# Time-mix weights folded ahead of a two-quarter pipeline, three decision trees in one stage, and state bounds from ScalarE's sums of squares

### What is the reference?

```python
# block 0: a state space scan with clipped states, 16 states for each channel
delta = softplus(x @ Wd + bd); Bm = x @ WB + bB; Cm = x @ WC + bC; A = -exp(A_log)
def step(h, inps):
    bar_A = exp(minimum(d_t[:, :, None] * A, 2.0))
    bar_B = clip(d_t[:, :, None] * B_t[:, None, :], -2.0, 2.0)
    h = clip(bar_A * h + bar_B * x_t[:, :, None], -100.0, 100.0)
    y = sum(h * C_t[:, None, :], axis=-1) + x_t * D_param
# block 2: xx is x moved by one token; dconv is a causal convolution with decaying weights
k = einsum('btc,dc->btd', x * time_mix_k + xx * (1 - time_mix_k), Wk)   # v and r likewise
sr = sigmoid(r); kc = exp(minimum(k, 60.0)); kv = kc * v
out = (sr * dconv(kv) / (dconv(kc) + 1e-8)) @ Wo.T
# block 3: three networks q, k, v, each a tree of depth 4 that picks one of 16 leaves
for _ in range(4):
    score = einsum('nd,nd->n', xf, node_w[cur]) + node_b[cur]
    cur = 2 * cur + 1 + (score >= 0)
sel = one_hot(cur - 15, 16)
hidden = relu(einsum('nd,ldh->lnh', xf, w1) + b1) * sel
out = einsum('lnh,lho->no', hidden, w2) + sel @ b2
```

### What does the change do?

In the state space scan the largest state of each unit is no longer taken by VectorE's reduction: ScalarE squares the unit's states and adds them up, and the limit that the sums are held to is 0.999 times 100 squared. In the time mix the weights are scaled once by the mix and by one minus it, and a projection is two products that add up in PSUM, of x and of x read one column earlier; buffers are doubled, and the projection, the clamp and the store of quarters overlap. In block 3 one stage walks the three trees, with the node biases added by VectorE's comparison in place of TensorE products, and one turn makes 96 rows, 32 for each network. Longer runs of removed lines are left out below; they stand in the kernel above.

```diff
...
@@ -501,6 +501,7 @@
 
 STATES = 16
 H_LIMIT = 100.0
+SUM_LIMIT = 0.999 * H_LIMIT * H_LIMIT
 
 
 def ssm_states(nc, K, w, name, xn, delta, flat, peak, stepwise, fetch=()):
@@ -519,6 +520,7 @@
         drive = M.sb(f"{name}_drive", [P, 2, QW])
         h = M.sb(f"{name}_h", [P, 3, QW])
         hc = M.sb(f"{name}_hc", [P, 3, QW])
+        squares = M.sb(f"{name}_squares", [P, QW])
         peaks = M.sb(f"{name}_peaks", [P, len(units)])
         b_ps = M.ps(f"{name}_b_ps", [P, 2, QW])
         c_ps = M.ps(f"{name}_c_ps", [P, 2, QW])
@@ -566,11 +568,22 @@
 
             @block.scalar
             def _(act):
+                def measure(u):
+                    act.wait_ge(S.state_ready, u + 1)
+                    if u >= 1:
+                        act.wait_ge(S.peak_read, u)
+                    act.activation(squares[:], h[:, u % 3], ACT.Square, accum_out=peaks[:, u:u + 1]) \
+                        .then_inc(S.peak_read, 1)
+
                 for u, (s, q) in enumerate(units):
                     if u >= 3:
                         act.wait_ge(S.state_ready, u - 2)
                     act.activation(decay[:, u % 3], delta[:, cols(q, QW)], ACT.Exp,
                                    scale=w.a[:, s:s + 1]).then_inc(S.decay_ready, 1)
+                    if u >= 1:
+                        measure(u - 1)
+                measure(len(units) - 1)
+                act.wait_ge(S.peak_read, len(units))
 
             @block.gpsimd
             def _(pool):
@@ -609,6 +622,8 @@
                 def walk(u):
                     s, q = units[u]
                     now, dec, drv = h[:, u % 3], decay[:, u % 3], drive[:, u % 2]
+                    if u >= 3:
+                        dve.wait_ge(S.peak_read, u - 2)
                     dve.wait_ge(S.drive_ready, u + 1)
                     dve.wait_ge(S.decay_ready, u + 1)
                     if q % per_seq == 0:
@@ -636,8 +651,6 @@
                 def output(u):
                     s, q = units[u]
                     dve.wait_ge(S.state_ready, u + 1)
-                    dve.tensor_reduce(peaks[:, u:u + 1], h[:, u % 3], AX_X, ALU.max,
-                                      apply_absolute_value=True).then_inc(S.peak_read, 1)
                     dve.wait_ge(S.c_ready, u + 1)
                     if u >= 3:
                         dve.wait_ge(S.y_added, u - 2)
@@ -777,7 +790,7 @@
                 chain = Chain(dve, S.dve_chain)
                 dve.wait_ge(S.row_ready, 1)
                 chain(dve.tensor_reduce(within[:, 0:1], row[0:1, 0:P], AX_X, ALU.max))
-                chain(dve.tensor_scalar(within[:, 1:2], within[:, 0:1], H_LIMIT, None, ALU.is_le))
+                chain(dve.tensor_scalar(within[:, 1:2], within[:, 0:1], SUM_LIMIT, None, ALU.is_le))
                 chain(dve.tensor_scalar(flag[:], within[:, 1:2], -1.0, 1.0, ALU.mult, ALU.add))
     return nc.values_load(flag[:], min_val=0, max_val=1)
 
@@ -951,20 +964,20 @@
         M = Memory(nc, ctx)
         w, small = weights.a_w, weights.a_small
         inv_mix = M.sb("b2a_inv_mix", [P, 3])
+        w_now = M.sb("b2a_w_now", [P, 3, P])
+        w_ahead = M.sb("b2a_w_ahead", [P, 3, P])
         lam = M.sb("b2a_lam", [P, QW])
-        mixed = M.sb("b2a_mixed", [P, 3, QW])
-        part = M.sb("b2a_part", [P, 3, QW])
-        kc = M.sb("b2a_kc", [P, QW])
+        kc = M.sb("b2a_kc", [P, 2, QW])
         kv = M.sb("b2a_kv", [P, QW])
-        sr = M.sb("b2a_sr", [P, QW])
+        sr = M.sb("b2a_sr", [P, 2, QW])
         sums = M.sb("b2a_sums", [P, 2, 1 + QW])
         den = M.sb("b2a_den", [P, QW])
...
+        out = M.sb("b2a_out", [P, 2, QW])
+        kvr_ps = M.ps("b2a_kvr_ps", [P, 2, 3, QW])
+        o_ps = M.ps("b2a_o_ps", [P, 2, QW])
+        per_seq = T // QW
+        with stage(nc, "decayed", "mixed", "projected", "powered", "opened", "kc_clamped", "kv_ready",
+                   "out_ready", "o_ready", "stored", "dve_chain", "act_chain") as (block, S):
 
             @block.scalar
             def _(act):
@@ -974,67 +987,101 @@
                 act.activation(small[:, 1:2], small[:, 1:2], ACT.Exp).then_inc(S.decayed, 1)
                 for q in range(QUARTERS):
                     act.wait_ge(S.kc_clamped, q + 1)
-                    act.activation(kc[:], kc[:], ACT.Exp).then_inc(S.act_done, 1)
-                    act.activation(sr[:], kvr_ps[:, 2], ACT.Sigmoid).then_inc(S.act_done, 1)
+                    act.activation(kc[:, q % 2], kc[:, q % 2], ACT.Exp).then_inc(S.powered, 1)
+                    if q >= 2:
+                        act.wait_ge(S.out_ready, q - 1)
+                    act.activation(sr[:, q % 2], kvr_ps[:, q % 2, 2], ACT.Sigmoid).then_inc(S.opened, 1)
 
             @block.tensor
             def _(pe):
+                def project(q):
+                    ahead = 1 if q % per_seq == 0 else 0
+                    if q >= 2:
+                        pe.wait_ge(S.kv_ready, q - 1)
+                        pe.wait_ge(S.opened, q - 1)
+                    for i in range(3):
+                        pe.matmul(kvr_ps[:, q % 2, i], w_now[:, i], xn[:, cols(q, QW)], start=True,
+                                  stop=False)
+                        ins = pe.matmul(kvr_ps[:, q % 2, i, ahead:], w_ahead[:, i],
+                                        xn[:, q * QW + ahead - 1:(q + 1) * QW - 1], start=False, stop=True)
+                    ins.then_inc(S.projected, 1)
+
+                def output(q):
+                    pe.wait_ge(S.out_ready, q + 1)
+                    if q >= 2:
+                        pe.wait_ge(S.stored, q - 1)
+                    pe.matmul(o_ps[:, q % 2], w[:, 3], out[:, q % 2], start=True, stop=True) \
+                        .then_inc(S.o_ready, 1)
+
+                pe.wait_ge(S.mixed, 6)
+                project(0)
+                project(1)
                 for q in range(QUARTERS):
...
+                    if q + 2 < QUARTERS:
+                        project(q + 2)
+                    output(q)
 
             @block.vector
             def _(dve):
                 chain = Chain(dve, S.dve_chain)
...
+
+                def clamp(q):
                     dve.wait_ge(S.projected, q + 1)
-                    dve.tensor_scalar(kc[:], kvr_ps[:, 0], K_CLAMP, None, ALU.min) \
+                    if q >= 2:
+                        dve.wait_ge(S.kv_ready, q - 1)
+                    dve.tensor_scalar(kc[:, q % 2], kvr_ps[:, q % 2, 0], K_CLAMP, None, ALU.min) \
                         .then_inc(S.kc_clamped, 1)
...
+
+                def first_sum(q, i):
+                    if q % per_seq == 0:
+                        return dve.memset(sums[:, i, 0:1], 0.0)
+                    return dve.tensor_copy(sums[:, i, 0:1], sums[:, i, QW:QW + 1])
+
+                def weigh(q):
+                    power = kc[:, q % 2]
+                    dve.wait_ge(S.powered, q + 1)
+                    dve.tensor_tensor(kv[:], power, kvr_ps[:, q % 2, 1], ALU.mult).then_inc(S.kv_ready, 1)
+                    dve.wait_ge(S.kv_ready, q + 1)
+                    for i, a in ((1, power), (0, kv[:])):
+                        chain(first_sum(q, i))
+                        chain(dve.tensor_tensor_scan(sums[:, i, 1:], lam[:], a, sums[:, i, 0:1],
                                                      ALU.mult, ALU.add))
-                    chain(dve.scalar_tensor_tensor(out=den[:], in0=kc[:], scalar=small[:, 1:2],
+                    chain(dve.scalar_tensor_tensor(out=den[:], in0=power, scalar=small[:, 1:2],
                                                    in1=sums[:, 1, 0:QW], op0=ALU.mult, op1=ALU.add))
                     chain(dve.tensor_scalar(den[:], den[:], K_EPS, None, ALU.add))
                     chain(dve.reciprocal(den[:], den[:]))
                     chain(dve.scalar_tensor_tensor(out=kv[:], in0=kv[:], scalar=small[:, 1:2],
                                                    in1=sums[:, 0, 0:QW], op0=ALU.mult, op1=ALU.add))
                     chain(dve.tensor_tensor(kv[:], kv[:], den[:], ALU.mult))
-                    if q >= 1:
-                        dve.wait_ge(S.o_ready, q)
-                    dve.tensor_tensor(out[:], kv[:], sr[:], ALU.mult).then_inc(S.out_ready, 1)
+                    dve.wait_ge(S.opened, q + 1)
+                    if q >= 2:
+                        dve.wait_ge(S.o_ready, q - 1)
+                    dve.tensor_tensor(out[:, q % 2], kv[:], sr[:, q % 2], ALU.mult).then_inc(S.out_ready, 1)
+                    dve.wait_ge(S.out_ready, q + 1)
+
+                def store(q):
                     dve.wait_ge(S.o_ready, q + 1)
                     x_out = x[:, cols(q, QW)]
-                    dve.tensor_tensor(x_out, x_out, o_ps[:], ALU.add).then_inc(S.stored, 1)
+                    dve.tensor_tensor(x_out, x_out, o_ps[:, q % 2], ALU.add).then_inc(S.stored, 1)
+
+                chain(dve.tensor_scalar(inv_mix[:], small[:, 2:5], -1.0, 1.0, ALU.mult, ALU.add))
+                for i in range(3):
```

(117 more changed lines are left out.)

### What does the profiler show before the change?

How to read it: one execution, slowest core, us unless ns; L and a number is a source line. 1 busy time by engine, 2 the same in 40 slices (tenths; PEclk the granted TensorE clock), 3 DMA queues, 4 the chain that set the end, 5 groups by cost and what they waited for, 6 DMA issues and landing times. The chain is left out here.

```text
span 4415.9 us, 101377 instructions
## 1 busy us (share of the span) xinstructions
PE 3848.7 (87%) x41169; PEld 2051.4 (46%) x41169; DVE 2820.5 (64%) x5118; ACT 2279.4 (52%) x4217; POOL 1361.4 (31%) x645
## 2 busy tenths in 40 slices
PE   6769789989859973999999999898999879998998
PEld 3234332333334431666566666666666632334435
DVE  6963446776743346877787777777878656672235
ACT  2213136777723322766666676667666625552222
POOL 3520001111100002666565666666666400000000
PEclk9979778999979986999999999999999979998889
DMA  1000016666611000232322322323222210000000
GB/s 48 1 1 0 0 54 210 201 203 200 211 44 38 0 0 18 71 91 61 88 61 58 95 60 60 89 59 92 60 59 60 50 47 1 1 1 1 0 0 10
DMA packets 157444, 265.33 MB, mean 60 GB/s; under 512 B 34099, under 2 KB 69269, under 8 KB 154541
## 3 DMA queue, kind: packets, MB, share of 16 engines
q1 hardware_dynamic: 156706, 258.59, 20.1%
q10 hardware_dynamic: 268, 0.19, 0.0%
HBM read 89.97 MB, written 68.16 MB: 36 GB/s over the span
## 5 line engine op out<-in xcount | busy, mean ns | idle before, releaser
L2099 POOL TENSOR_TENSOR b2f_norm<-b2f_norm,b2f_minus_half 128x16 f32<-128x16 f32 x192 | 554.9, 2909 | 275.9 <-DVE b2f_norm L2440 275.9
L2089 POOL TENSOR_TENSOR b2f_q<-b2f_q,b2f_q_part 128x1024 f32<-128x1024 f32 x96 | 228.1, 2376 | 900.7 <-DVE b2f_q_part L2430 900.7
L1548 ACT ACTIVATE b1a_weights<-b1a_b_ps 128x512 f32<-128x512 f32 x512 | 277.2, 596 | 40.2 <-PE b1a_b_ps L1471 38.4
L1661 DVE TENSOR_REDUCE b1a_tops<-b1a_a_ps 128x1 f32<-128x512 f32 (+3 forms) x512 | 244.3, 501 | 42.4 <-PE b1a_a_ps L1427 40.8
L1640 DVE TENSOR_REDUCE b3a_tops<-b3a_a_ps 128x1 f32<-128x512 f32 (+3 forms) x384 | 194.4, 551 | 107.2 <-PE b3a_a_ps L1427 104.6
L2439 DVE TENSOR_REDUCE b2f_norm<-xn 128x16 f32<-128x1024 f32 x192 | 234.2, 1220 | 12.4 <-ACT xn L2323 5.2
L2382 ACT ACTIVATE b2f_v_rows<-b2f_q_ps 128x1024 f32<-128x1024 f32 x96 | 98.3, 1024 | 274.4 <-DMA b2f_values<-b2f_v_rows 164.7
L2332 ACT ACTIVATE b2f_prob<-b2f_odd_ps,b2f_bias,b2f_norm 128x64 f32<-128x64 f32 x768 | 232.7, 447 | 12.8 <-DVE b2f_bias L2456 11.7
L1360 POOL TENSOR_SCALAR b1a_k_op<-b1a_k_op,b1a_extra 128x1024 bf16<-128x1024 bf16 x32 | 90.6, 2843 | 480.1 <-ACT b1a_k_op L1569 480.1
L2332 ACT ACTIVATE b2f_prob<-b2f_even_ps,b2f_bias,b2f_norm 128x64 f32<-128x64 f32 x768 | 232.6, 451 | 2.3 <-DVE b2f_bias L2456 2.3
L2092 POOL TENSOR_TENSOR b2f_k<-b2f_k,b2f_k_part 128x1024 f32<-128x1024 f32 x96 | 227.5, 2370 | 1.0 <-DVE b2f_k_part L2430 1.0
(11 more groups left out here) (515 smaller groups left out, 8767.3 us busy)
## 6 DMA issues: line engine op xcount, KB each, us to landing
b2f_values<-b2f_v_rows SPq DMA_DIRECT2D x1534, 64.0 KB, 2.0
position_scratch<-b1a_e_sb SPq DMA_DIRECT2D x128, 512.0 KB, 3.0
b1a_band<-position_scratch SPq DMA_DIRECT2D x128, 384.0 KB, 3.8
b2f_wqkv<-in_b2f_wqkv SPq DMA_DIRECT2D x6, 1536.0 KB, 6.6
b2f_turn<-in_c_rotary SPq DMA_DIRECT2D x6, 1024.0 KB, 8.3
b2f_wo<-in_b2f_wo SPq DMA_DIRECT2D x6, 512.0 KB, 9.4
b1f_up<-in_b1f_up SPq DMA_DIRECT2D x1, 2304.0 KB
b1f_down<-in_b1f_down SPq DMA_DIRECT2D x1, 2304.0 KB
```

The source lines that it names most:

```text
L1548: act.activation(weights[:, s % P_RING, c, lo:QW], b_room(s, c)[:, lo:QW], ACT.Exp).then_inc(S.exps_ready, 1)
L1661: ins = dve.tensor_reduce(out, src, AX_X, ALU.max)
L2089: pool.tensor_tensor(G.q[:, g % 2], G.q[:, g % 2], G.q_part[:], ALU.add) \
L2099: pool.tensor_tensor(part, part, G.minus_half[:, 0:HEADS], ALU.pow) \
```

### How fast was the old version?

| | before |
|---|---|
| time, median of 3 runs | 4413.27 us (4411.63 to 4413.48) |
| time of the profiled execution | 4417.82 us |
| its span | 4415.9 us |
| granted TensorE clock, mean | 0.926 of 2.4 GHz |
| busy: TensorE, VectorE, ScalarE, GpSimd | 3848.7, 2820.5, 2279.4, 1361.4 us |

### What happened to the run time?

New time over old: 0.9692, so faster.

The changed kernel takes 4276.8 us (median of 4 runs, 4275.16 to 4282.15) against 4413.38 before (median of 4 runs too): a ratio of 0.9692, 95% interval 0.9675 to 0.9709, so 136.6 us less. The profiled execution has a span of 4280.4 us against 4415.9.

| stretch | before, us | after, us | difference |
|---|---|---|---|
| up to the scan's inputs | 26.4 | 31.2 | +4.8 |
| the scan and its inputs, to the last product that sums over states | 253.6 | 216.9 | -36.7 |
| unchanged stages up to the time mix | 1336.7 | 1335.5 | -1.2 |
| time mix | 106.3 | 64.1 | -42.2 |
| six layers of block 2, norm, projections (unchanged) | 1896.4 | 1891.1 | -5.3 |

The account below looks back on a forecast made before the run. VectorE and the waits between stages were taken to bound the kernel in all three places. Savings of 38 + 43 + 42 + 3 = 126 us gave 4288 us, between 4265 and 4312, with a 0.95 chance of faster.

Parts of the forecast that it names:

- The scan: 38 us forecast: State space scan: moving the largest-state reductions off VectorE to waiting ScalarE saves 38 of their 43.9 us, as neighbouring instructions overlap.
- The time mix: 43 us forecast: Time mix: 90.6 us become four rounds of about 11.9, 48 us in all, with the first quarter no earlier; saves 43.
- The trees: 42 us forecast, and 3 of clock: Block 3: three trees at 27.3 us, 82 in all, become 40 in one stage, saving 42; clock may return 3.
- 48 score products without the bias products take about 25: Block 3 trees: the score part, about 25 us, of the 40 expected, beside walk about 7, barrier and turn about 8.
- The 3 us of clock: Block 3: second and third MLP no longer follow a stretch of 0.51 granted clock, which may give back 3 us.
- The slower rival: Scan: a sum of squares exceeds the new limit, the scan is walked again, time about 10,200 us; chance of slower 0.03.

### Why was the prediction right?

The time fell by 136.6 us where 125 were forecast. The main cause is the work and the waits that left the bounding engine's path in the three edited stages: 36.7, 42.2 and 55.3 us, 134.2 of the two traces' difference of 135.5; the small rest is sums of opposite sign in stages that no edit touches. In the 134.2 are 5.5 us by which the MLPs were shorter, which no edit is shown to have brought; they were luck, as were 4.8 us lost at the program's start.

**The scan: 38 us forecast, 36.7 in the traces.** The step was that VectorE has no idle time there, and that ScalarE, which waits 182 of its us, can take the squares. It held: with the maxima back on VectorE and nothing else changed, the 64 units spanned 231.5 us again in place of 195.3. Of the 1.9 us that are missing between 38 and the 36.1 by which the units shortened, a scan that lasted 2.34 us once gives 1.1 and the product with C, 0.751 us in place of 0.742, another 0.6.

**The time mix: 43 us forecast, 42.2 in the traces.** The step was four rounds of 11.9 us, bounded by VectorE's chain, behind a start no earlier than before. The rounds took 47.4 us in all against 48 forecast, and the first product came 15.7 us into the stage (before 14.7). As forecast, two projections stood before it: for 4.3 us the first quarter's exponential was done while VectorE waited to clamp the second quarter. What gives the 42 us is halved, though: with folded weights and separate waits but no running ahead the stage took 85.1 us, against 106.3 before and 64.1 after. So 21 us come from the mixing that left the chain and from a wait that no longer includes a sigmoid and its 1.28 us table load, and 21 from projecting two quarters ahead, which takes 28 off the rounds and adds 7 at the start. The Trainium skill, ScalarE: Activation LUTs, section What ACT_TABLE_LOAD costs, gives about 1283 ns for the load, and these traces agree with 1.283 us.

**The trees: 42 us forecast, and 3 of clock; 55.3 in the traces.** The mechanism was right; the term that was mis-sized is "48 score products without the bias products take about 25" us. That is about 48 times the 0.53 us that a product took when full and one-row products alternated; alone they took 18.5 us, 0.385 each (0.43 where the granted clock stood at 0.50). The walk, the barrier and the turn to rows took 13.3 us in place of the 15 forecast. With the bias products back in the shared stage, the scores took 51.1 us; with as many set apart behind the scores, 41.1. So each product costs less in a run of its own kind, and leaving the bias products out is worth 31 to 33 us. Walking the trees in one stage rather than three is worth 18.5 us (293.2 us for trees and MLPs one at a time, 274.7 together).

**The 3 us of clock are not shown.** The forecast was that the second and third MLP gain when they no longer follow a stretch of low granted clock. The MLPs became 5.5 us shorter in the traces (79.0, 75.3 and 76.7 us, before 79.2, 79.0 and 78.3), but not because the walks between them went. With the walks put back between them they took 77.0, 76.8 and 76.7 us, 2 us less each than before the change; and with only the time mix's quarters put in turn, so that MLP follows MLP as in the changed kernel, they took 79.3, 79.4 and 79.6, as long as before. What sets their clock from one execution to the next stays open.

**The slower rival** was that a sum of squares crosses its limit and the scan is walked again. It did not happen, but its price was far too low: 10,200 us was given for the whole, by a one-column memset of 0.06 us. With the limit set back to 100 for the sums, the walk ran and the kernel took 42483 us, because the three operations take 0.15 to 0.16 us each and, with the drains and the loop between them, a step takes 1.17.

### What carries over to other kernels?

Where one engine is without a gap and its neighbour waits most of the time, the busy time of a moved instruction, less what neighbours overlap (0.09 us of 0.69 for each reduction here), was a good forecast. In a chain of stages look first for what can leave the chain (a scaling folded into weights, a wait that names one more producer than it needs) and then for running ahead; here they were worth the same. Running ahead also has a price at the start, 7 us here, part of it from the order in which the first two quarters are taken. A bias added by a product of one row cost as much here as a product of 128 rows, 0.44 us; add it where the result is read anyway.

### What did the runs show of the hardware?

**The granted clock at the start of a stage differs between executions of the same instructions.** Two MLPs follow one another with the same idle time of TensorE, 1.68 us. In the changed kernel the second went on at a granted clock of 1.00:

```profile
4029.67 1.12 PE L410 MATMUL b3f_q_y_ps<-b3f_gates,b3f_b 16*128 16x512 f32 x2
4032.47 0.37 PE L390 MATMUL b3f_k_g_ps<-b3f_gates_short,b3f_pick 16*128 16x512 bf16 x1 [1.68 <-PEq L41]
4032.77 1.12 PE L394 MATMUL b3f_k_h_ps<-xn,b3f_k_up 128*128 128x512 f32 x2
```

In the changed kernel with only the time mix's quarters put in turn, the same instructions fell to 0.50, the lower of the two levels (1.2 GHz), and stayed there for some 9 us:

```profile
4041.50 1.12 PE L410 MATMUL b3f_q_y_ps<-b3f_gates,b3f_b 16*128 16x512 f32 x2
4044.30 0.58 PE L390 MATMUL b3f_k_g_ps<-b3f_gates_short,b3f_pick 16*128 16x512 bf16 x1 [1.68 <-PEq L41]
4044.80 2.07 PE L394 MATMUL b3f_k_h_ps<-xn,b3f_k_up 128*128 128x512 f32 x2
```

Over the second MLP that is 75.3 us against 79.4:

```profile
4032.80:4108.10 75.30, 75.14 (x168) 25.59 (x167) 24.11 (x35) 21.98 (x32) 0.00 (x0) 1.00 0.00 1
```

```profile
4044.80:4124.20 79.40, 79.40 (x168) 26.50 (x167) 24.07 (x35) 21.98 (x32) 0.00 (x0) 0.94 0.00 1
```

The Trainium skill, TensorE: Matmul & The Clock Gate, section What's actually happening, says that how many of a kernel's first products run at the lower clock varies from run to run. These two traces show such a difference inside a kernel, at the start of a stage.

**Unchanged stages varied more than some effects.** The stretch of block 2's six layers with the norm and projections behind them, the same instructions in every run, took 1896.4 us before, 1891.1 after, and between 1873.8 and 1890.8 in five of the experiments. It is shown for the kernel before and for the changed kernel with the largest states taken by VectorE again (us, busy us of PE, PEld, DVE, ACT, POOL, granted clock):

```profile
1723.00:3619.40 1896.40, 1730.17 (x31529) 1177.19 (x31530) 1440.79 (x1998) 1238.56 (x2368) 1133.58 (x544) 0.97 0.26 67
```

```profile
1681.70:3557.60 1875.90, 1718.54 (x31528) 1175.02 (x31528) 1444.49 (x1998) 1237.04 (x2368) 1132.04 (x544) 0.97 0.26 67
```

The granted clock is 0.97 in both; TensorE is busy 1730 us in one and 1719 in the other. What causes the 20 us stays open. It is why the lengths of the edited stages, and not the times alone, carry the verdicts here.

**A product of one row and 16 columns took 0.44 us**, as long as one of 128 rows, when 16 of a kind followed one another at a granted clock of 0.50; where the two alternated and added up in the same columns, a pair took 1.07 us at the same clock.
